# The first layer's fourth group of expert rows: from VectorE's sums to diagonal weights and TensorE

## The chip, the cores and the metric

The kernel runs on one core of one Trainium2 chip. The metric is device time in microseconds (us) of one execution; the time of a kernel is the median of its runs. A core has five engines that run side by side and meet at semaphores: TensorE (PE in the profile, matmuls; PEld is its weight load), VectorE (DVE), ScalarE (ACT), GpSimd (POOL) and SyncE (SP).

## The reference

A small language-model tower: token embedding, then layer 0 (four recurrent threads with a windowed attention, then a mixture of experts picked by product keys), then layer 1 (attention, and a second attention over the 16 best keys). 16 sequences of 512 tokens, width 128. The change lies in the last two lines of layer 0's mixture:

```python
s, idx = jax.lax.top_k(sub_scores, K)                 # 8 heads, two halves of a key, 8 best each
best_s, best_pos = jax.lax.top_k(all_scores, K)       # 8 best pairs of 64 in each head
indices = jnp.take_along_axis(all_idx, best_pos, axis=-1)
w_down = w_down_embed[indices]                        # 64 experts a token, rows of 128
w_up = w_up_embed[indices]
x = jnp.einsum('nd,nhkd->nhk', q_tok, w_down)         # 64 dot products a token
x = jax.nn.gelu(x)
vals = x * jax.nn.softmax(best_s, axis=-1)            # 64 weights a token
out = jnp.einsum('nhk,nhkd->nd', vals, w_up)          # the weighted sum of 64 rows
```

## The kernel before, in words

Layer 0 cuts the 512 steps into 64 tiles of 8 steps by 16 sequences, so a tile is 128 tokens, one to a partition. A token's 64 expert rows ("slots"; each holds 128 numbers of w_down and 128 of w_up) are gathered by 64 indirect DMAs of POOL a tile, one for each slot, into `rows`. The 64 slots are four groups of 16.

The work is a pipeline of rounds (66, of which 62 stand in a loop whose body holds two). Round n runs the eight recurrent steps and the window attention of tile n, the mixing, keys and expert indices of tile n-1, and the dot products, gelu, weights and weighted sum of tile n-2. Each engine has its own program, written out by hand in `round_`; the order in a round is the order of the code. An engine works strictly in that order.

- POOL: `gather(t)` waits for `idx_ready` (DVE's L931), then issues 64 gathers (L398). A group's first gather waits until the tile before no longer needs the group's rows: `group_added` for groups 0 to 2, `tile_added` for group 3. An embedding gather stands ahead of each tile's.
- DVE: the dot products of a group (`down`, L948) lie in the gaps of recurrent steps 1 to 7, two steps for a group (the last: step 7 alone). A group's first waits for its rows. Behind step 7 stand gelu, the weights `val` (L963) and, in `add_last_up`, the sum of group 3.
- ACT: for groups 0 to 2 `spread_weights` makes 16 matrices of 128x128 with the weights of a slot on the diagonal (L712). The matrices have two sets of 16, used in turn.
- PE: for groups 0 to 2 `add_up` waits for all 16 diagonals of the group and multiplies each with its 16 rows of w_up, all summed in one PSUM bank, `S[0]` (L552).
- DVE's closing add (L983) joins that bank to `h1` and signals `tile_added`. PE's `beat` of the next round (L463, L465) waits for it, as it writes the same bank; ahead of `beat` PE has recurrent step 0 of the next round (L448). DVE's L855 (`thr`) then reads what `beat` made.

In the tail of a round, group 3 thus goes another way than the other three: 16 instructions on DVE (15 x L979, one L977), in two accumulators in turn, `h1` and `h_odd`, then L981, which adds the two.

Of the kernel before, what the change touches and what calls it, by code (L numbers as in the profile page):

```python
# [23 lines left out]
P = 128  # L24
# [17 lines left out]
UP_GROUPS = 3  # L42
# [81 lines left out]
def layer0(nc, d, hidden):  # L124
# [3 lines left out]
    with ExitStack() as ctx:  # L128
# [93 lines left out]
        h_odd = sb("h_odd", [P, P])  # L222
# [148 lines left out]
        def _(pool):  # L371
# [17 lines left out]
            def gather(t, par):  # L389

                wait_apart(pool, (weights_in, LOADS), (idx_ready, t + 1))
                for g in range(GROUPS):
                    if at_least(t, 1):

                        wait_apart(pool, (weights_in, LOADS), (group_added, UP_GROUPS * (t - 1) + g + 1)
                                   if g < UP_GROUPS else (tile_added, t))
                    for j in range(g * GS, (g + 1) * GS):
                        pool.indirect_dma_start(out=rows[:, j, :], out_offset=None, in_=d["experts"],  # L398
                                                in_offset=bass.IndirectOffsetOnAxis(ap=idx[par][:, j:j + 1].bitcast(U32), axis=0)
                                                ).then_inc(rows_in[g], 16)  # L400
# [17 lines left out]
        def _(pe):  # L418
# [126 lines left out]
            def add_up(n, g, mixing):  # L545

                if mixing:
                    pe.wait_ge(key_top, 4 * (n + 1) + 2)
                pe.wait_ge(diag_ready, GS * (UP_GROUPS * n + g + 1))  # L550
                for j in range(GS):
                    m = pe.matmul(S[0][:, 0:P], weights_diag[g % 2][:, j, :], rows[:, g * GS + j, P:2 * P],  # L552
                                  start=(g == 0 and j == 0), stop=(g == UP_GROUPS - 1 and j == GS - 1))
                m.then_inc(group_added, 1)

            def round_(n, par, gru=True, inputs=True, mixing=True, experts=True):
# [45 lines left out]
                if experts:  # L602
                    add_up(n - 2, 2, mixing)

# [9 lines left out]
        def _(act):  # L614
# [91 lines left out]
            def spread_weights(n, g):  # L706

                act.wait_ge(val_ready, UP_GROUPS * n + g + 1)
                if g > 1 or at_least(n, 1):
                    act.wait_ge(group_added, UP_GROUPS * n + max(g - 1, 0))  # L710
                for j in range(g * GS, (g + 1) * GS):
                    nc.scalar.activation(weights_diag[g % 2][:, j % GS, :], ident[:, :], ACT.Copy, scale=val[:, j:j + 1]  # L712
                                         ).then_inc(diag_ready, 1)

            def round_(n, par, gru=True, inputs=True, mixing=True, experts=True):
# [51 lines left out]
                if experts:  # L767
                    gelu(n - 2, 3)

# [10 lines left out]
        def _(dve):  # L780
# [177 lines left out]
            def weigh(n, g, par):  # L958
# [5 lines left out]
                if g < UP_GROUPS:  # L964
                    m.then_inc(val_ready, 1)
                else:
                    own.then(m)

            def add_last_up(n, par):

                for j in range(UP_GROUPS * GS, SLOTS):
                    row, w = rows[:, j, P:2 * P], val[:, j:j + 1]
                    if j > UP_GROUPS * GS + 1:
                        own.wait_lag(1)
                    acc = h_odd if j % 2 else h1[par]
                    if j == UP_GROUPS * GS + 1:
                        own.mark(V.tensor_scalar(acc[:, :], row, w, None, ALU.mult))  # L977
                    else:
                        own.mark(V.scalar_tensor_tensor(acc[:, :], row, w, acc[:, :], ALU.mult, ALU.add))  # L979
                own.wait()  # L980
                own.then(V.tensor_tensor(h1[par][:, :], h1[par][:, :], h_odd[:, :], ALU.add))  # L981
                dve.wait_ge(group_added, UP_GROUPS * (n + 1))
# [8 lines left out]
            def round_(n, par, gru=True, inputs=True, mixing=True, experts=True):  # L991
# [62 lines left out]
                if experts:  # L1054
                    weigh(n - 2, 3, par)
                    add_last_up(n - 2, par)
# [907 lines left out]
```

## Time and profile before

| | us |
|---|---|
| median of 3 runs (lowest, highest) | 8068.59 (8060.89, 8069.78) |
| the profiled execution, its span | 8085.46, 8083.7 |
| busy PE, PEld | 6841.3 (85%), 5890.3 (73%) |
| busy DVE, ACT, POOL | 6194.3 (77%), 3775.3 (47%), 5222.4 (65%) |

The page of the profile first gives busy times and then 40 slices of the span; in these, the DMA engines move about 100 GB/s up to slice 27 and little after it, which is where layer 0 ends (its last gather starts 5516.2 us into the span). Groups of instructions follow, with the idle time ahead of them and what ended it. Busy PE is not PE at its peak, as matmuls are pipelined and run at one of two clocks. Since every engine works in its own order, a time between two of its instructions, and the reason of each wait, says more than a share of the span.

### The profile page before, as it was taken

To read this page: it belongs to the slowest core of one execution; us is meant where nothing else is said; L and a number is where in the kernel's file an instruction comes from.
4 is the path that set the end of the run, shared out by engine and by line. 5 is a ranking of instruction groups with operands and counts; after the bars stand their busy time and mean duration, and the time that the engine had idled before them with its cause. 6 is when DMAs were issued, how large, how long until landed. Compare 5 with 4: busy or idle time off the path is not lost. (4 is left out here: it accounts for less than half of the span.)

```text
span 8083.7 us, 152053 instructions
## 1 busy us (share of the span) xinstructions
PE 6841.3 (85%) x44352; PEld 5890.3 (73%) x44352; DVE 6194.3 (77%) x29017; ACT 3775.3 (47%) x10994; POOL 5222.4 (65%) x5147
## 2 busy tenths in 40 slices
PE   7878888788888888878788888855999999999999
PEld 6877777777787877777777787753666666666667
DVE  4777777777777777777777777763889888888886
ACT  3434444344444444444444443433666555565653
POOL 2777777777777777777777777774444444444443
PEclk7767777776776767777777677767999999999995
DMA  1333333333333333333333333332000000000000
GB/s 60 102 103 103 103 103 103 103 103 102 104 102 103 104 102 103 103 102 103 102 104 102 103 104 102 104 103 65 22 17 22 17 17 20 19 17 20 20 10 5
DMA packets 260996, 607.74 MB, mean 75 GB/s; under 512 B 75184, under 2 KB 110000, under 8 KB 260144
## 3 DMA queue, kind: packets, MB, share of 16 engines
q0 software_dynamic: 198656, 541.33, 22.8%
q1 hardware_dynamic: 61616, 59.07, 2.1%
q14 instruction: 553, 4.53, 0.2%
q8 instruction: 171, 2.80, 0.1%
HBM read 558.17 MB, written 8.39 MB: 70 GB/s over the span
## 5 line engine op out<-in xcount | busy, mean ns | idle before, releaser
L398 POOL DMA_INDIRECT rows<-experts_dram,idx_of x4096 | 4002.9, 977 | 1265.1 <-issue 1247.7
L1299 POOL TENSOR_TENSOR f_p<-f_s,f_e 128x512 f32<-128x512 f32 x512 | 639.9, 1269 | 1260.8 <-DVE f_s L1688 1066.2
L552 PE MATMUL S<-rows,weights_diag_of 128*128 128x128 f32 x6144 | 1032.7, 347 | 333.7 <-ACT weights_diag_of L712 328.3
L552 PEld LDWEIGHTS S<-rows,weights_diag_of 128*128 128x128 f32 x6144 | 1004.5, 260 | 360.1 <-ACT weights_diag_of L712 328.3
L948 DVE CUSTOM_DVE_ANT_0 rows<-rows,q_tok_of 128x128 f32<-128x128 f32 x4096 | 969.6, 286 | 367.5 <-DMA rows<-experts_dram,idx_of 366.7
L448 PEld LDWEIGHTS nr_bank<-h_t_of,w_hh 128*128 128x128 f32 x8192 | 1088.1, 213 | 213.7 <-DVE h_t_of L845 167.7
L448 PE MATMUL nr_bank<-h_t_of,w_hh 128*128 128x16 f32 x8192 | 1081.1, 275 | 137.3 <-DVE h_t_of L845 137.1
L712 ACT ACTIVATE weights_diag_of<-ident,val 128x128 f32<-128x128 f32 x3072 | 918.2, 389 | 30.3 <-DVE val L963 30.3
L448 PE MATMUL z_bank<-h_t_of,w_hh 128*128 128x16 f32 x4096 | 623.9, 286 | 0.0
L643 ACT ACTIVATE tr<-r_in 128x64 f32<-128x64 f32 x512 | 131.6, 257 | 1003.6 <-DVE r_in L826 1003.6
L448 PEld LDWEIGHTS z_bank<-h_t_of,w_hh 128*128 128x128 f32 x4096 | 589.9, 222 | 0.0
L1649 DVE TENSOR_REDUCE a_nmax<-SA 128x1 f32<-128x512 f32 x512 | 328.9, 684 | 313.2 <-PE SA L1413 312.5
L1471 PEld LDWEIGHTS FO<-v_f_seq,f_pt 128*128 128x128 f32 x4096 | 556.8, 211 | 0.4 <-issue 0.4
L1471 PE MATMUL FO<-v_f_seq,f_pt 128*128 128x17 f32 x4096 | 546.5, 267 | 0.0
L1436 PEld LDWEIGHTS TB<-ident,a_p 128*128 128x128 f32 x2048 | 221.3, 144 | 422.1 <-issue 384.9
L1597 ACT COPY a_pt<-TB 128x512 f32<-128x512 f32 x512 | 299.7, 585 | 439.0 <-PE TB L1436 435.5
L1603 ACT COPY f_pt<-TB 128x512 f32<-128x512 f32 x512 | 300.3, 587 | 314.5 <-PE TB L1446 313.6
L1611 ACT ACTIVATE a_p<-SA,a_nmax 128x512 f32<-128x512 f32 x512 | 355.1, 694 | 112.2 <-DVE a_nmax L1649 100.4
L1617 ACT ACTIVATE f_e<-SF,f_nmax 128x512 f32<-128x512 f32 x512 | 355.2, 694 | 106.6 <-DVE f_s L1680 106.5
L1671 DVE MAX8 top_a<-SF 128x8 f32<-128x512 f32 x512 | 330.2, 686 | 77.1 <-PE SF L1426 76.4
L1446 PE MATMUL TB<-ident,f_p 128*128 128x128 f32 x2048 | 359.1, 302 | 24.9 <-POOL f_p L1299 18.8
L1436 PE MATMUL TB<-ident,a_p 128*128 128x128 f32 x2048 | 345.7, 293 | 30.3 <-ACT a_pt L1597 22.2
(215 smaller groups left out, 14036.7 us busy)
## 6 DMA issues: line engine op xcount, KB each, us to landing
rows<-experts_dram,idx_of POOLq DMA_INDIRECT x4096
swapped_q<-raw_q SPq DMA_DIRECT2D x128, 128.0 KB, 2.0
swapped_k<-raw_k SPq DMA_DIRECT2D x128, 128.0 KB, 2.0
pe_rows<-pe_dram SPq DMA_DIRECT2D x64, 64.0 KB, 1.9
hidden<-h_of SPq DMA_DIRECT2D x64, 64.0 KB, 2.1
h_a_seq<-hidden SPq DMA_DIRECT2D x16, 256.0 KB, 2.8
out<-f_out SPq DMA_DIRECT2D x16, 256.0 KB, 2.3
emb<-tok_w_dram,tile_ids POOLq DMA_INDIRECT x64, 2.5
```

Source lines behind the costliest of these rows:

```text
L398: pool.indirect_dma_start(out=rows[:, j, :], out_offset=None, in_=d["experts"], in_offset=bass.IndirectOffsetOnAxis(ap=idx[par][:, j:j + 1 ...
L448: m = pe.matmul(out[:, k * B:(k + 1) * B], w_hh[:, c:c + P], prev[:, k, :], start=(k == 0 and g != 0), stop=True, skip_group_check=True)
L552: m = pe.matmul(S[0][:, 0:P], weights_diag[g % 2][:, j, :], rows[:, g * GS + j, P:2 * P], start=(g == 0 and j == 0), stop=(g == UP_GROUPS ...
L712: nc.scalar.activation(weights_diag[g % 2][:, j % GS, :], ident[:, :], ACT.Copy, scale=val[:, j:j + 1]).then_inc(diag_ready, 1)
L948: own.mark(V.tensor_tensor_reduce(row, row, q_tok[par][:, :], 1.0, 0.0, ALU.mult, ALU.add, xd[:, g * GS + j:g * GS + j + 1]))
L1299: pool.tensor_tensor(f_p[:, i % 2, e, :], f_s[:, i % 2, e, :], f_e[:, i % 2, e, :], ALU.mult).then_inc(f_probs, 1)
L1436: m = pe.transpose(TB[:, c * P:(c + 1) * P], a_p[:, e, c * P:(c + 1) * P], ident[:, :])
L1446: m = pe.transpose(TB[:, c * P:(c + 1) * P], f_p[:, i % 2, e, c * P:(c + 1) * P], ident[:, :])
L1471: m = pe.matmul(FO[:, at:at + HD + 1], f_pt[:, i % 2, e, k, :], v_f[par][:, k, 2 * p + e, :], start=(c == 0 and e == 0 and k == 0), stop=( ...
L1611: nc.scalar.activation(a_p[:, e, :], SA[:, e * T:(e + 1) * T], ACT.Exp, bias=a_nmax[:, e:e + 1], accum_out=a_sum[:, j % 2, 2 * c + e:2 * c ...
L1617: nc.scalar.activation(f_e[:, i % 2, e, :], SF[:, e * T:(e + 1) * T], ACT.Exp, bias=f_nmax[:, e:e + 1]).then_inc(f_exp, 1)
L1671: own.mark(V.max(top_a[:, e, :], SF[:, e * T:(e + 1) * T]))
```

## The change

Group 3 of a tile is treated like the other groups: `spread_weights` for it on ACT at the end of the round, `add_up` for it on PE right behind that of group 2, the sum of all 64 slots in `S[0]`. DVE keeps the closing add alone. The counts in the semaphores go by four groups instead of three. `h_odd` goes.

```diff
-UP_GROUPS = 3
-        h_odd = sb("h_odd", [P, P])
@@ POOL, gather
-                        wait_apart(pool, (weights_in, LOADS), (group_added, UP_GROUPS * (t - 1) + g + 1)
-                                   if g < UP_GROUPS else (tile_added, t))
+                        wait_apart(pool, (weights_in, LOADS), (group_added, GROUPS * (t - 1) + g + 1))
@@ PE, add_up
-                pe.wait_ge(diag_ready, GS * (UP_GROUPS * n + g + 1))
+                pe.wait_ge(diag_ready, GS * (GROUPS * n + g + 1))
                 for j in range(GS):
                     m = pe.matmul(S[0][:, 0:P], weights_diag[g % 2][:, j, :], rows[:, g * GS + j, P:2 * P],
-                                  start=(g == 0 and j == 0), stop=(g == UP_GROUPS - 1 and j == GS - 1))
+                                  start=(g == 0 and j == 0), stop=(g == GROUPS - 1 and j == GS - 1))
@@ PE, round_
                 if experts:
                     add_up(n - 2, 2, mixing)
+                    add_up(n - 2, 3, mixing)
@@ ACT, spread_weights and round_
-                act.wait_ge(val_ready, UP_GROUPS * n + g + 1)
+                act.wait_ge(val_ready, GROUPS * n + g + 1)
                 if g > 1 or at_least(n, 1):
-                    act.wait_ge(group_added, UP_GROUPS * n + max(g - 1, 0))
+                    act.wait_ge(group_added, GROUPS * n + max(g - 1, 0))
                 if experts:
                     gelu(n - 2, 3)
+                    spread_weights(n - 2, 3)
@@ DVE
-                if g < UP_GROUPS:
-                    m.then_inc(val_ready, 1)
-                else:
-                    own.then(m)
-
-            def add_last_up(n, par):
-
-                for j in range(UP_GROUPS * GS, SLOTS):
-                    row, w = rows[:, j, P:2 * P], val[:, j:j + 1]
-                    if j > UP_GROUPS * GS + 1:
-                        own.wait_lag(1)
-                    acc = h_odd if j % 2 else h1[par]
-                    if j == UP_GROUPS * GS + 1:
-                        own.mark(V.tensor_scalar(acc[:, :], row, w, None, ALU.mult))
-                    else:
-                        own.mark(V.scalar_tensor_tensor(acc[:, :], row, w, acc[:, :], ALU.mult, ALU.add))
-                own.wait()
-                own.then(V.tensor_tensor(h1[par][:, :], h1[par][:, :], h_odd[:, :], ALU.add))
-                dve.wait_ge(group_added, UP_GROUPS * (n + 1))
+                m.then_inc(val_ready, 1)
+
+            def add_ups(n, par):
+
+                dve.wait_ge(group_added, GROUPS * (n + 1))
                 V.tensor_tensor(h1[par][:, :], h1[par][:, :], S[0][:, 0:P], ALU.add).then_inc(tile_added, 1)
```

PE, from the last recurrent step of a round to `beat` of the next, inside the loop's body. L448 is a recurrent step, L552 the sum of a group, L463 and L465 are `beat`. Before:

```order
L448 MATMUL nr_bank<-h_t_of,w_hh 128x16 x8
L448 MATMUL z_bank<-h_t_of,w_hh 128x16 x4
L550 ISA
L552 MATMUL S<-rows,weights_diag_of 128x128 x16
L443 REGISTER_ALU
L448 MATMUL nr_bank<-h_t_of,w_hh 128x16 x8
L448 MATMUL z_bank<-h_t_of,w_hh 128x16 x4
L463 MATMUL S<-w_beat,h_t_of 128x128
```

And now, with line numbers three lower, as those of the changed kernel are:

```order
L445 MATMUL nr_bank<-h_t_of,w_hh 128x16 x8
L445 MATMUL z_bank<-h_t_of,w_hh 128x16 x4
L547 ISA
L549 MATMUL S<-rows,weights_diag_of 128x128 x16
L547 ISA
L549 MATMUL S<-rows,weights_diag_of 128x128 x16
L440 REGISTER_ALU
L445 MATMUL nr_bank<-h_t_of,w_hh 128x16 x8
L445 MATMUL z_bank<-h_t_of,w_hh 128x16 x4
L460 MATMUL S<-w_beat,h_t_of 128x128
```

A second set of 16 matmuls, with a wait of its own (the ISA row), now stands between group 2's and the next round's first recurrent step, which waited only for DVE's last recurrent result before.

DVE at the same place, from the weights of group 3 to the start of the next round. L963 makes `val`, L979 and L977 are the sums in two accumulators (rows that repeat are left out), L983 is the closing add, L826 the next round's first recurrent step. Before:

```order
L963 SCALAR_TENSOR_TENSOR val<-g,prob_of 128x16
L979 SCALAR_TENSOR_TENSOR h_of<-rows,val,h_of 128x128
L977 TENSOR_SCALAR h_odd<-rows,val 128x128
...
L981 TENSOR_TENSOR h_of<-h_of,h_odd 128x128
L982 REGISTER_ALU
L983 TENSOR_TENSOR h_of<-h_of,S 128x128
L75 ISA
```

And now:

```order
L962 SCALAR_TENSOR_TENSOR val<-g,prob_of 128x16
L968 TENSOR_TENSOR h_of<-h_of,S 128x128
L74 ISA
L823 REGISTER_ALU
L824 ISA
L825 TENSOR_TENSOR r_in<-nr_bank,x_gates_of 128x64
```

Between the weights and the closing add nothing is left on DVE; the add waits for PE's last matmul of group 3, and the next round stands behind the add.

## Rows read from the trace of the kernel before

**Rows 1.** The page's costliest groups: busy us, mean ns | idle before, releaser.

```profile
L398 POOL DMA_INDIRECT rows<-experts_dram,idx_of x4096 | 4002.9, 977 | 1265.1 <-issue 1247.7
```

**Rows 2.** All gathers (line 398): ns min/median/max, first and last start.

```profile
L398 POOL DMA_INDIRECT rows<-experts_dram,idx_of x4096: 942/947/3112, 149.7 to 5516.2; - x196
```

**Rows 3.** All index results (line 931), the same columns.

```profile
L931 DVE SCALAR_TENSOR_TENSOR idx_of<-row_i,row_j x64: 224/225/229, 148.7 to 5428.8; 128x64 int32<-128x64 f32 x64
```

**Rows 4.** DVE's timeline, two rounds: start, length, instruction [idle before <-releaser].

```profile
1321.69 0.23 DVE L931 SCALAR_TENSOR_TENSOR idx_of<-row_i,row_j 128x64 int32<-128x64 f32 x1
...
1348.87 0.22 DVE L832 SCALAR_TENSOR_TENSOR np<-tr,hn_b 128x64 f32<-128x64 f32 x1 [1.01 <-ACT tr L643]
...
1399.26 0.17 DVE L963 SCALAR_TENSOR_TENSOR val<-g,prob_of 128x16 f32<-128x16 f32 x1
...
1403.49 0.22 DVE L931 SCALAR_TENSOR_TENSOR idx_of<-row_i,row_j 128x64 int32<-128x64 f32 x1
...
1407.43 0.29 DVE L948 CUSTOM_DVE_ANT_0 rows<-rows,q_tok_of 128x128 f32<-128x128 f32 x1 [3.45 <-DMA rows<-experts_dram,idx_of]
...
1408.67 0.23 DVE L832 SCALAR_TENSOR_TENSOR np<-tr,hn_b 128x64 f32<-128x64 f32 x1
...
1431.06 0.29 DVE L948 CUSTOM_DVE_ANT_0 rows<-rows,q_tok_of 128x128 f32<-128x128 f32 x1 [3.02 <-DMA rows<-experts_dram,idx_of]
...
1488.96 0.23 DVE L931 SCALAR_TENSOR_TENSOR idx_of<-row_i,row_j 128x64 int32<-128x64 f32 x1
```

**Rows 5.** ACT's timeline in the same round: diagonals of group 2, then the tanh.

```profile
1399.47 4.79 ACT L712 ACTIVATE weights_diag_of<-ident,val 128x128 f32<-128x128 f32 x16 [0.45 <-DVE val L963]
...
1407.16 0.28 ACT L643 ACTIVATE tr<-r_in 128x64 f32<-128x64 f32 x1
```

**Rows 6.** DVE's timeline, index results two rounds apart.

```profile
4513.16 0.23 DVE L931 SCALAR_TENSOR_TENSOR idx_of<-row_i,row_j 128x64 int32<-128x64 f32 x1
...
4679.82 0.23 DVE L931 SCALAR_TENSOR_TENSOR idx_of<-row_i,row_j 128x64 int32<-128x64 f32 x1
```

**Rows 7.** DVE's timeline, two tails: across the loop's end, then inside its body.

```profile
1330.90 0.18 DVE L963 SCALAR_TENSOR_TENSOR val<-g,prob_of 128x16 f32<-128x16 f32 x1
...
1335.83 0.29 DVE L983 TENSOR_TENSOR h_of<-h_of,S 128x128 f32<-128x128 f32 x1
1339.80 0.23 DVE L826 TENSOR_TENSOR r_in<-nr_bank,x_gates_of 128x64 f32<-128x64 f32 x1 [3.69 <-remote]
...
1342.14 0.67 DVE L855 TENSOR_TENSOR thr<-S,x_tok_of 128x512 f32<-128x512 f32 x1
...
1413.85 0.17 DVE L963 SCALAR_TENSOR_TENSOR val<-g,prob_of 128x16 f32<-128x16 f32 x1
...
1422.96 0.69 DVE L855 TENSOR_TENSOR thr<-S,x_tok_of 128x512 f32<-128x512 f32 x1 [1.54 <-PE S L465]
```

**Rows 8.** PE's timeline: groups 1 and 2, a recurrent step, beat; a late group.

```profile
1389.28 3.74 PE L552 MATMUL S<-rows,weights_diag_of 128*128 128x128 f32 x32
1392.85 1.86 PE L448 MATMUL nr_bank<-h_t_of,w_hh 128*128 128x16 f32 x16
1394.55 1.04 PE L448 MATMUL z_bank<-h_t_of,w_hh 128*128 128x16 f32 x8
...
1404.31 6.53 PE L552 MATMUL S<-rows,weights_diag_of 128*128 128x128 f32 x32 [1.72 <-ACT weights_diag_of L712]
...
1419.17 0.77 PE L463 MATMUL S<-w_beat,h_t_of 128*128 128x128 f32 x2 [2.40 <-DVE h_of L983]
...
5468.36 5.48 PE L552 MATMUL S<-rows,weights_diag_of 128*128 128x128 f32 x32 [32.59 <-ACT weights_diag_of L712]
```

**Rows 9.** Busy us by stretch (PE PEld DVE ACT POOL), PE's granted clock, DMA share, GB/s.

```profile
1389.20:1392.90 3.70, 3.70 (x37) 3.70 (x35) 3.60 (x24) 1.15 (x4) 2.84 (x3) 1.00 0.36 105
1419.00:1423.00 4.00, 3.83 (x18) 3.87 (x19) 1.88 (x11) 0.66 (x3) 2.94 (x4) 0.50 0.41 115
```

**Rows 10.** POOL's timeline, the gather beneath the later of the two tails.

```profile
1416.78 2.31 POOL L398 DMA_INDIRECT rows<-experts_dram,idx_of  x1 [0.30 <-issue]
```

More of the change, by code:

```diff
@@ L1055, in round_ @@
                     weigh(n - 2, 3, par)
-                    add_last_up(n - 2, par)
+                    add_ups(n - 2, par)
                 own.wait()
```

## The prediction, made before the changed kernel had run

> **What bounds the kernel now.** The slices of the profile's page split the run in two: some 5,530 us in which POOL and the DMA engines work (the first layer) and 2,550 us in which they hardly do. The change lies in the first, so I read that one engine by engine, POOL first. The page's row of the gathers shows 4,096 of them, 64 for each of 64 tiles, and that the idle time ahead of them is almost all "issue": POOL waits for nobody [rows 1]. Seen one by one, a gather has a median of 947 ns [rows 2], and the issue gap ahead of each adds 1247.7/4096 = 0.30 us. So 64 gathers take 64 x 1.25 = 80 us, and the index results that DVE makes for each tile follow each other by (5428.8 - 148.7)/63 = 83.8 us [rows 3]. POOL sets the pace of the layer, and everything else has to fit in 83.8 us.
>
> What decides is therefore how much room the other engines have. I took the time from one index result to the next, the last thing that POOL needs of a round, and looked at where DVE waited for rows in between. From 1321.69 to 1403.49 it is 81.80, from 1403.49 to 1488.96 it is 85.47 [rows 4]. Inside the second stretch DVE waited 3.45 for the last group's rows and 3.02 for the next tile's first. Little of that is room. The instruction behind the first wait, L832 at 1408.67, also needs ACT's tanh, which ended at 1407.16 + 0.28 = 1407.44 [rows 5], so without the wait it comes 1.2 earlier, not 3.45. Behind the second stands the same L832; in the round before, where no rows were waited for, it waited 1.01 for ACT all the same [rows 4], so 2.0 are room. The path alone takes 81.80 and 85.47 - 3.2 = 82.3, mean 82.0. Two other rounds, 4513.16 to 4679.82, take 166.66 [rows 6], mean 83.3 with nothing taken off. I use the mean of the two pairs, 82.65: DVE's path is 83.8 - 82.65 = 1.15 us a round short of being the bound itself.
>
> **The change, part by part.** In the tail of each round it removes from DVE 15 L979, one L977 and L981. It adds 16 activations on ACT, 16 matmuls of 128x128 on PE (32 in the profile, which shows each twice), and DVE waits for these. On PE they stand ahead of the next round's first recurrent step, and all 16 wait until the sixteenth diagonal is ready (L550). I count from the end of val (L963) to the start of thr (L855) of the next round, where all three engines have met again.
>
> Before, there are two kinds of rounds, since the loop holds two. Inside the loop body: val ends at 1413.85 + 0.17 = 1414.02, thr starts at 1422.96: 8.94 us, PE's beat being last. Across the loop's end: val ends at 1331.08, the closing add starts at 1335.83, DVE's next instruction follows only at 1339.80, and thr starts at 1342.14: 11.06 us [rows 7].
>
> After: ACT starts 0.04 after val and needs 4.79 for 16 diagonals, and PE starts 0.05 after that (group 2 shows both: val ends at 1399.43, diagonals 1399.47 to 1404.26, matmuls from 1404.31) [rows 4, 5, 8]; 4.88 so far. The 32 matmuls take 3.74 where PE had been kept busy (2.4 GHz granted, 1.00), 6.53 after a gap of 1.72, and 5.48 after a gap of 32.59 [rows 8, 9]. Here PE will have stood for some 8 us, so I take 6.0, the middle of the two that had a gap. The last matmul ends 10.88 after val. From there
> - inside the body PE still has to do the recurrent step, 2.74 at the high clock (1392.85 to 1395.59), and beat, 16 x 3.74/32 = 1.87, so thr starts at 10.88 + 4.61 = 15.5: 6.6 later than before;
> - across the loop's end DVE adds (0.05), goes round (1339.80 - 1335.83 = 3.97) and needs 2.34 to thr, so 10.88 + 6.36 = 17.24: 6.2 later. PE's 4.61 fits beside it, and so does ACT's own way round the loop.
>
> Mean 6.4 us a round. The ends: with everything at 2.4 GHz (3.74) 13.2 and 15.0, so 4.3 and 3.9 later, mean 4.1. With everything at 1.2 GHz (0.50 granted in beat [rows 9]): matmuls 6.53, recurrent step twice 2.74, beat 1419.17 to 1422.96 = 3.8, so thr at 11.41 + 9.3 = 20.7, 11.8 and 9.6 later, mean 10.7.
>
> DVE's saved 5 us are inside these differences; nothing stands behind them on DVE that could start earlier. Costs I set to nothing: ACT is idle in the tail (its 16 activations lie only in this chain); the store of the finished rows starts some 6 us later but is needed a round later; POOL's wait for group 3 now hangs on the matmuls instead of the closing add, 48 gathers, some 60 us, behind them. If that cover went, POOL would stall by what is missing, and it has none of that now.
>
> **The gathers and the port.** One gather took 2.31 us instead of 0.95, and it ended as DVE's sums ended [rows 10]. Over all, mean less median is 977 - 947 = 30 ns, so at most 64 x 30 ns = 1.9 us a tile [rows 1, 2]. This gives POOL time back, but not to the sum as long as POOL has room to spare. The Trainium skill (SBUF — State Buffer, "Who interferes with whom") says that a DVE instruction with two SBUF inputs shuts out a GpSimd one that reads SBUF, whichever starts first holding the port pair to its end. By that rule the change frees POOL and speaks for a faster kernel; the row agrees with the rule, and what it would give is the second rival below.
>
> **The sum.** A round of DVE's path becomes 82.65 + 6.4 = 89.05, longer than POOL's 83.8, so POOL starts to wait for indices and the layer runs at 89.05: 5.25 a round more. 61 tails lie ahead of the last index that is made in a full round: 61 x 5.25 = 320. At the end, the last tile's sum comes 6 us later and its gathers start nearer to their indices by some 3: +3. The profiled execution took 8085.5 with a span of 8083.7; 323 more are 8408. The median of the runs is 17 below the profiled one, so 8068.6 + 323 = 8392, given as 8390. The second layer is untouched.
>
> **The rivals.**
> - PE stays at 1.2 GHz through the tail and the start of the round. For it: beat ran at 0.50 in the rows, after a gap. Against it: here beat comes behind 9 us of unbroken matmuls, and group 2's 6.53 for 32 is already less than beat's rate would make it, 32 x 3.8/16 = 7.6, so the clock rose before its end. The path is 83.3 + 10.7 = 94.0, +10.2 x 61 = 622: 8690. Everything at 2.4 GHz is the mirror of it: 82.0 + 4.1 = 86.1, +2.3 x 61 = 140: 8210.
> - Faster: POOL stays the bound and gets its port back. It needs the tail to grow by less than 1.15 us, which it would if matmuls followed diagonals one by one and the next round's step were not behind them; then the stretched gathers vanish, 64 x 1.4 (2.31 - 0.95) = 87 us: 7980. Against it stands the single wait for all 16 diagonals; 4.88 pass before PE starts, as much as all of DVE's work before.
> - No change: the waits for rows absorb everything. In one pair 3.45 + 3.02 are as large as 6.4, and someone who takes all of a wait for room gets 8069. Against it: ACT is late behind both waits (above), and DVE's path as taken above leaves 1.15 of a round, not 6.4.
> - The change is made as said: the order of the engines shows the group's diagonals, matmuls and add, and no sum left on DVE.
>
> **How the numbers follow.** Forecast 78%, its own range 8290 to 8490 (tail 5 to 8 us). PE slow 10%, PE fast all along 4%, faster 4%, no change 4%. A measurement here tells 0.2%, 16 us, from no change. Faster 0.04, within 0.2% 0.04, slower 0.92. The range for 8 in 10 is 8230 to 8570: it takes in most of the way to both ends of PE's clock and leaves out the two small cases of the other sign.
>
> **What would show it.** In the changed profile: gathers that wait for idx once a tile, some 4 us or more; index results 89 us apart; waits of DVE for rows gone; val to thr 15.5 and 17.2; 32 matmuls of the fourth group in 5.5 to 6.5 us after 4.8 of diagonals; no gather of over 2 us beneath the tail. The forecast is wrong if POOL still never waits, if PE's 32 matmuls take under 4 or the beat behind them over 3 us, or if DVE's path from thr to the indices, taken as unchanged, shortens or grows with PE's clock: the two kinds of pairs differ by 1.3 us a round, 80 us in all.

## The result, and the profile after

| | us |
|---|---|
| before, median of 4 runs beside the changed kernel | 8068.75 |
| changed, median of 4 runs (lowest, highest) | 8404.66 (8394.74, 8413.54) |
| ratio, 95% interval | 1.0418 (1.0400 to 1.0436) |
| span of the profiled execution, before and changed | 8083.7, 8392.9 |

The changed kernel takes 336 us more. The page of its profile, busy times and four of its costliest groups (busy us, mean ns | idle before, releaser):

```profile
span 8392.9 us, 156026 instructions
PE 6938.7 (83%) x46400; PEld 6011.9 (72%) x46400; DVE 5892.0 (70%) x27929; ACT 4078.6 (49%) x12018; POOL 5146.0 (61%) x5147
...
L395 POOL DMA_INDIRECT rows<-experts_dram,idx_of x4096 | 3925.6, 958 | 1644.7 <-issue 1254.9
L549 PE MATMUL S<-rows,weights_diag_of 128*128 128x128 f32 x8192 | 1422.6, 354 | 762.9 <-ACT weights_diag_of L710 762.9
...
L947 DVE CUSTOM_DVE_ANT_0 rows<-rows,q_tok_of 128x128 f32<-128x128 f32 x4096 | 969.8, 286 | 69.9 <-DMA rows<-experts_dram,idx_of 69.9
...
L968 DVE TENSOR_TENSOR h_of<-h_of,S 128x128 f32<-128x128 f32 x64 | 18.4, 288 | 736.1 <-PE S L549 736.1
```

DVE is busy for some 300 us less than before, and the kernel is slower: what DVE no longer sums, it now waits for. The closing add (L968) alone waits 736.1 us for PE. The gathers took 4002.9 us before [rows 1] and take 3925.6 now, and POOL's idle time ahead of them holds something new. All gathers and all index results, by line (ns min/median/max, first and last start; then what ended POOL's idle time, us and times):

```profile
L395 POOL DMA_INDIRECT rows<-experts_dram,idx_of x4096: 942/946/1422, 149.5 to 5819.8; - x196
...
  issue: 1254.9, 4037
  DVE idx_of L930: 389.7, 59
...
L930 DVE SCALAR_TENSOR_TENSOR idx_of<-row_i,row_j x64: 224/225/227, 148.5 to 5734.7; 128x64 int32<-128x64 f32 x64
```

POOL waits 59 times for DVE's index result, 389.7/59 = 6.6 us each; before, its whole wait for indices was 1265.1 - 1247.7 = 17.4 us [rows 1], ahead of the first tile. No gather is longer than 1.42 us; before one took 3.11 [rows 2]. Index results follow each other by (5734.7 - 148.5)/63 = 88.7 us, against 83.8 [rows 3].

The tails of two rounds, first across the loop's end, then inside its body. DVE's timeline (start, length, instruction [idle before <-releaser]):

```profile
1398.76 0.18 DVE L962 SCALAR_TENSOR_TENSOR val<-g,prob_of 128x16 f32<-128x16 f32 x1
1410.52 0.29 DVE L968 TENSOR_TENSOR h_of<-h_of,S 128x128 f32<-128x128 f32 x1 [11.58 <-PE S L549]
1414.17 0.22 DVE L825 TENSOR_TENSOR r_in<-nr_bank,x_gates_of 128x64 f32<-128x64 f32 x1 [3.37 <-remote]
...
1417.09 0.69 DVE L854 TENSOR_TENSOR thr<-S,x_tok_of 128x512 f32<-128x512 f32 x1 [0.47 <-PE S L462]
...
1487.60 0.17 DVE L962 SCALAR_TENSOR_TENSOR val<-g,prob_of 128x16 f32<-128x16 f32 x1
1499.31 0.29 DVE L968 TENSOR_TENSOR h_of<-h_of,S 128x128 f32<-128x128 f32 x1 [11.54 <-PE S L549]
...
1505.30 0.69 DVE L854 TENSOR_TENSOR thr<-S,x_tok_of 128x512 f32<-128x512 f32 x1 [1.92 <-PE S L462]
```

ACT and PE in the first of these tails:

```profile
1398.97 4.78 ACT L710 ACTIVATE weights_diag_of<-ident,val 128x128 f32<-128x128 f32 x16 [0.83 <-DVE val L962]
...
1403.80 6.68 PE L549 MATMUL S<-rows,weights_diag_of 128*128 128x128 f32 x32 [6.78 <-ACT weights_diag_of L710]
1410.70 1.95 PE L445 MATMUL nr_bank<-h_t_of,w_hh 128*128 128x16 f32 x16 [0.22 <-issue]
...
1413.58 0.78 PE L460 MATMUL S<-w_beat,h_t_of 128*128 128x128 f32 x2
```

The windows of the sums, of `beat`, and of a stretch in the middle of a round (busy us of PE PEld DVE ACT POOL, PE's granted clock, DMA share, GB/s):

```profile
1403.80:1410.50 6.70, 6.68 (x32) 6.49 (x32) 0.00 (x0) 0.00 (x0) 5.18 (x6) 0.55 0.40 116
1413.60:1416.80 3.20, 3.20 (x17) 3.20 (x18) 1.88 (x9) 0.66 (x3) 2.59 (x3) 0.53 0.42 122
1549.00:1554.00 5.00, 5.00 (x47) 5.00 (x47) 4.44 (x32) 3.86 (x16) 3.78 (x5) 1.00 0.37 105
```

From the end of val to the start of thr it is 18.15 and 17.53 us, against 11.06 and 8.94 for the two tails of [rows 7]. The three steps stand one behind the other: 16 diagonals (4.78), 32 matmuls (6.68, at a granted clock of 0.55, near the lower of the two levels, 1.2 GHz), then step and `beat`. DVE and ACT are idle in the window of the matmuls.

### The profile page after: what moved, and what is told of

Same layout as the page of the kernel before. It is cut to its first block and busy times, and to the rows that moved or that the text cites. A ratio compares the mean times of both kernels' runs of the same rounds, so it can differ in the third digit from the quotient of the medians.

```text
span 8392.9 us, 156026 instructions
## 1 busy us (share of the span) xinstructions
PE 6938.7 (83%) x46400; PEld 6011.9 (72%) x46400; DVE 5892.0 (70%) x27929; ACT 4078.6 (49%) x12018; POOL 5146.0 (61%) x5147
## 5 line engine op out<-in xcount | busy, mean ns | idle before, releaser
L395 POOL DMA_INDIRECT rows<-experts_dram,idx_of x4096 | 3925.6, 958 | 1644.7 <-issue 1254.9
L549 PE MATMUL S<-rows,weights_diag_of 128*128 128x128 f32 x8192 | 1422.6, 354 | 762.9 <-ACT weights_diag_of L710 762.9
L549 PEld LDWEIGHTS S<-rows,weights_diag_of 128*128 128x128 f32 x8192 | 1381.1, 267 | 805.5 <-ACT weights_diag_of L710 755.3
L710 ACT ACTIVATE weights_diag_of<-ident,val 128x128 f32<-128x128 f32 x4096 | 1223.8, 388 | 85.7 <-DVE val L962 85.7
L445 PEld LDWEIGHTS nr_bank<-h_t_of,w_hh 128*128 128x128 f32 x8192 | 995.8, 198 | 68.0 <-issue 45.2
L445 PE MATMUL nr_bank<-h_t_of,w_hh 128*128 128x16 f32 x8192 | 985.0, 262 | 20.1 <-DVE h_t_of L844 11.1
L445 PE MATMUL z_bank<-h_t_of,w_hh 128*128 128x16 f32 x4096 | 554.6, 268 | 0.0
L968 DVE TENSOR_TENSOR h_of<-h_of,S 128x128 f32<-128x128 f32 x64 | 18.4, 288 | 736.1 <-PE S L549 736.1
L445 PEld LDWEIGHTS z_bank<-h_t_of,w_hh 128*128 128x128 f32 x4096 | 518.6, 198 | 0.0
L831 DVE SCALAR_TENSOR_TENSOR np<-tr,hn_b 128x64 f32<-128x64 f32 x512 | 116.7, 228 | 403.7 <-ACT tr L641 398.9
```

The lines of the kernel that those rows point to most:

```text
L445: m = pe.matmul(out[:, k * B:(k + 1) * B], w_hh[:, c:c + P], prev[:, k, :], start=(k == 0 and g != 0), stop=True, skip_group_check=True)
```

## The experiments

The theory: the change lengthens the chain val, diagonals, matmuls, step, beat, thr in the tail of each round, on a path of DVE that had about a microsecond of room below POOL's pace. The rivals: PE's added work costs as such; PE's clock does; POOL's port sets the time. The table sums up all runs. "Pace" is (last index start - first)/63 from the row of all index results. The last three columns are means over the 47 rounds of tiles 8 to 54, read from the starts of val, the closing add and thr in each kernel's timeline; the last two add up to a round. Pace and these columns come from the one profiled execution of a kernel, which need not lie at the median: most are within 18 us of it, but those of "one by one" (8070.22) and "longer tail, 5" (8073.83) are 34 and 36 us below, the fastest of their kernels.

| kernel | median us | ratio to before (95%) | pace | val to add | val to thr | thr to next val |
|---|---|---|---|---|---|---|
| before | 8068.75 | 1 | 83.8 | 4.9 | 10.1 | 73.8 |
| changed | 8404.66 | 1.0418 (1.0400 to 1.0436) | 88.7 | 11.7 | 18.0 | 71.0 |
| one by one | 8104.15 | 1.0040 (1.0023 to 1.0057) | 83.9 | 6.2 | 13.0 | 71.0 |
| PE kept busy | 8334.89 | 1.0310 (1.0278 to 1.0341) | 87.8 | 9.2 | 16.7 | 71.4 |
| no sums | 7996.5 | 0.9915 (0.9889 to 0.9941) | 82.7 | 0.3 | 6.4 | 76.5 |
| one-input fillers | 8017.15 | 0.9933 (0.9908 to 0.9958) | 82.7 | 4.9 | 10.0 | 72.9 |
| longer tail, 20 | 8370.9 | 1.0371 (1.0329 to 1.0412) | 88.3 | 11.5 | 16.7 | 72.0 |
| longer tail, 5 | 8109.98 | 1.0043 (1.0028 to 1.0059) | 83.8 | 6.6 | 12.4 | 71.6 |
| sums in idle time | 8428.9 | 1.0434 (1.0414 to 1.0454) | 88.8 | 11.6 | 18.1 | 71.2 |
| step first | 8278.44 | 1.0264 (1.0224 to 1.0303) | 86.7 | 11.3 | 15.5 | 71.5 |
| one by one, step first | 8050.85 | 0.9982 (0.9965 to 0.9999) | 83.4 | 7.7 | 12.0 | 71.5 |
| the same, add later | 8046.71 | 0.9979 (0.9961 to 0.9997) | 82.8 | 8.2 | 11.4 | 71.6 |
| half of group 3 | 8050.68 | 0.9964 (0.9951 to 0.9978) | 83.0 | 5.9 | 10.6 | 72.6 |

The means hide that there are two kinds of tails, inside the loop's body and across its end. For five kernels, over the same rounds (inside, across), with PE's granted clock in `beat`:

| kernel | val to thr | `beat` (clock) |
|---|---|---|
| before | 9.1, 11.2 | 3.75 (0.50), 3.78 (0.50) |
| changed | 17.4, 18.6 | 3.36 (0.59), 3.55 (0.55) |
| one by one | 10.6, 15.5 | 2.03 (1.00), 3.58 (0.54) |
| PE kept busy | 14.2, 19.4 | 2.23 (0.94), 3.66 (0.52) |
| step first | 13.9, 17.2 | 2.02 (1.00), 2.05 (1.00) |

### Is it the chain, or PE's work?

The changed kernel, with waits for single diagonals in group 3:

```diff
-                pe.wait_ge(diag_ready, GS * (GROUPS * n + g + 1))
+                if g < GROUPS - 1:
+                    pe.wait_ge(diag_ready, GS * (GROUPS * n + g + 1))
                 for j in range(GS):
+                    if g == GROUPS - 1:
+                        pe.wait_ge(diag_ready, GS * (GROUPS * n + g) + j + 1)
```

> The changed kernel, but in group 3 each of TensorE's sixteen pairs of matmuls waits for its own diagonal and not for all sixteen (ScalarE makes them at about 0.3 us apiece, 4.78 us in all). Theory A: the +336 us are the added chain in the tail of a round, val, then sixteen diagonals, then sixteen accumulating pairs of matmuls, one after the other. Laid side by side the accumulation ends soon after the last diagonal, at val + about 7.2 us and not val + 11.5 us as in the changed kernel, so a round loses about 4.3 us: 8405 - 61 x 4.3 = about 8143 us. Rival B: what costs is TensorE's added matmuls as work (it is at 83% of the span); their number is unchanged, so the time stays at about 8405 us.

Measured 8104.15: 301 us of the 336 are gone, with the same matmuls, activations and DVE instructions. Theory A holds, rival B falls. PE's timeline, across the loop's end and then inside its body:

```profile
1326.03 5.54 PE L552 MATMUL S<-rows,weights_diag_of 128*128 128x128 f32 x32 [2.23 <-ACT weights_diag_of L713]
1334.20 1.95 PE L445 MATMUL nr_bank<-h_t_of,w_hh 128*128 128x16 f32 x16 [2.62 <-issue]
...
1411.69 5.47 PE L552 MATMUL S<-rows,weights_diag_of 128*128 128x128 f32 x32 [2.41 <-ACT weights_diag_of L713]
1416.99 1.86 PE L445 MATMUL nr_bank<-h_t_of,w_hh 128*128 128x16 f32 x16
```

The matmuls now lie beside the diagonals; val to add falls from 11.7 to 6.2, more than expected. Of the 5.5 us, 5.0 reach thr, but not evenly: 6.7 inside the body, where `beat` now runs at 1.00, and 3.2 across the loop's end. There PE now idles 2.62 us ("issue") between the last matmul and the next round's step, and `beat` behind it takes 3.58 us at 0.54; in the changed kernel the same place shows an idle time of 0.22. That PE's long wait for diagonals hides it there is argued, not shown.

The second way to take a link out: PE makes the next round's step ahead of group 3.

```diff
                 if experts:
                     add_up(n - 2, 2, mixing)
+                if gru and not (isinstance(n, int) and n == TILES - 1):
+                    gru_step(n + 1, 0, odd)
+                if experts:
                     add_up(n - 2, 3, mixing)
```

(and `round_` no longer begins with that step, but for round 0).

> The changed kernel, but TensorE computes the first step of the next round's GRU ahead of group 3's matmuls and not behind them (the step does not need them; in the kernel before it stood where VectorE's sums hid it). Theory A: the tail val, diagonals, group 3, step, beat is one chain, so a link taken out of it counts: inside the loop's body r_in starts 0.3 us and not 1.7 us behind the closing add, and the beat 2.7 us earlier; across the loop's end VectorE waits 3.4 to 3.7 us for nothing on TensorE anyway, so little is won there. About 1 to 1.5 us per round: 8405 - 61 x 1.25 = about 8330 us. Rival B: the step is not on the path, since VectorE's r_in waits for other things too: 8405 us.

Measured 8278.44, 126 us below the changed kernel; 75 were expected. The step is on the path, so rival B falls. Val to thr falls by 2.4 us, close to the 2.74 of a step [rows 8], but that is no price of the step alone: it falls by 3.5 inside the body and by 1.4 across the loop's end, and `beat` now runs at 1.00 in both, 1.3 to 1.5 us shorter. The rest of a round grows by 0.5.

Both edits together:

> Both together: group 3's matmuls wait one by one for their diagonals, and the next round's first step stands ahead of them. The one-by-one kernel had rounds of 81.6 and 85.6 us in turn, the longer one with 2.6 us in which TensorE waits for instructions behind the loop's end. Theory A: the step ahead takes about 1.4 us from the first and 1.7 us from the second, so VectorE's path is about 82 us and GpSimd's 82.87 us (as in the two kernels without the sums) sets the pace: 8077 - 61 x 1.1 = about 8010 us, 0.8% faster than before. Rival B: the idle stretch behind the loop's end moves with the work and TensorE's clock stays low behind it, so that VectorE's path stays at 83.5 us or more: 8060 us or more.

Measured 8050.85, between the two and nearer to B. The edits don't add up: with the step ahead, PE comes to group 3 later (some 1.5 us behind val, 0.5 without it), and val to add grows from 6.2 back to 7.7 us; val to thr falls by 1.0 only, where about 1.5 was expected, and thr to val grows by 0.5. A round takes 83.4 us, 0.7 above the 82.7 that POOL takes by itself in the kernels without the sums, below.

### Is it PE's clock?

The changed kernel with 24 more matmuls while ScalarE makes the diagonals:

```diff
                     add_up(n - 2, 2, mixing)
+                    if gru:
+                        pe.wait_ge(ao_ready, n + 1)
+                        for j in range(24):
+                            pe.matmul(S[2][:, 0:P], ident[:, :], ident[:, :], start=True, stop=True, skip_group_check=True)
                     add_up(n - 2, 3, mixing)
```

> The changed kernel, with 24 matmuls added per round that multiply two constant tiles into a PSUM tile that is free then, placed between group 2 and group 3, so that TensorE works while ScalarE makes group 3's diagonals. Their result is read by nobody. Theory A: the 32 matmuls of group 3 take 6.68 us and the beat and step behind them are slow because the granted clock is at the lower of its two levels after an idle stretch of 6.8 us; with the stretch filled they take about 3.7 us, as group 2's 32 did in the kernel before, and a round loses about 3 to 4 us: about 8200 us. Rival B: TensorE's amount of work is what costs; then more work can only make it slower, 8405 us or more (up to 24 x 0.06 = 1.4 us per round, about 8500 us).

Measured 8334.89: 70 us below the changed kernel, where 200 were expected. More work on PE (the 24 take some 5.5 us a round, and not the 1.4 expected) made the kernel faster, so rival B falls, but theory A is only half right. PE's timeline behind the loop's end, and the windows of group 3 and of what follows; then the same inside the body:

```profile
1393.39 3.84 PE L549 MATMUL S<-rows,weights_diag_of 128*128 128x128 f32 x32 [1.34 <-ACT weights_diag_of L714]
1399.19 3.29 PE L445 MATMUL nr_bank<-h_t_of,w_hh 128*128 128x16 f32 x16 [1.96 <-issue]
...
1393.30:1397.20 3.90, 3.81 (x32) 3.65 (x32) 0.00 (x0) 0.04 (x1) 2.99 (x4) 1.00 0.39 112
1399.20:1411.00 11.80, 11.80 (x57) 11.80 (x58) 4.72 (x24) 0.77 (x3) 9.04 (x10) 0.51 0.38 108
...
1485.92 3.84 PE L549 MATMUL S<-rows,weights_diag_of 128*128 128x128 f32 x32 [1.55 <-ACT weights_diag_of L714]
1489.59 1.86 PE L445 MATMUL nr_bank<-h_t_of,w_hh 128*128 128x16 f32 x16
...
1489.80:1494.20 4.40, 4.40 (x41) 4.40 (x41) 2.10 (x10) 0.66 (x3) 3.33 (x4) 1.00 0.44 130
```

Here the group's 32 matmuls do run at 1.00 in 3.84 us, as expected. Across the loop's end the clock then falls to 0.51 behind an idle stretch of only 1.96 us, for the step and `beat`: what was won in the sums is paid back at once. Inside the body there is no such stretch, step and `beat` run at 1.00, and the gain stays. Val to add falls by 2.5 us on average; val to thr falls by 3.2 inside the body and grows by 0.8 across the loop's end, 1.2 less in the mean.

### Where is the bound without the change?

The kernel before without its sums, and with one-input instructions in their place:

```diff
-                for j in range(UP_GROUPS * GS, SLOTS):
...
-                own.then(V.tensor_tensor(h1[par][:, :], h1[par][:, :], h_odd[:, :], ALU.add))
+                for j in range(14):
+                    own.then(V.bn_stats(filler[:, :], ident[:, :]))
```

(the diff is that of the second; the first has no line in place of the sums).

> The kernel before without the sixteen weighted sums of group 3 on VectorE and without anything in their place: group 3's sixteen rows are not added (this part of the computation is left out). Theory A: in the kernel before, GpSimd's issue of gathers sets the pace; stretched gathers lie beneath VectorE's two-input sums, so without the sums the round falls to GpSimd's own 80.5 + 2.2 = 82.7 us at most: about 8000 us. Rival B: VectorE was the bound, and 61 x about 4.7 us of sums go: about 7780 us. Rival C: neither, the pace is set elsewhere: 8069 us.

> The kernel before, its sixteen weighted sums of group 3 replaced by fourteen one-input instructions on a constant tile that take VectorE about the same time (about 0.33 us each, 4.6 us in all); group 3's sixteen rows are not added (this part of the computation is left out). It holds VectorE's path as long as before and takes away the sums' second input. Theory A: the gathers of 2 to 3 us that lie beneath the sums are stretched by the two-input sums themselves; with one-input instructions no gather is above 2 us, and with GpSimd setting the pace a round goes to about 82.7 us: about 8000 us. Rival B: the stretch has nothing to do with the form of VectorE's instruction, or stretched gathers cost nothing: 8069 us.

Measured 7996.5 and 8017.15, nearest to theory A in both. Without any DVE time for group 3 the pace is 82.7 us; with all of it, but with one input, it is 82.7 too. So POOL sets it, and DVE's 4.9 us in the tail cost nothing in the pace. Of the one-input kernel, all gathers and what ended POOL's idle time:

```profile
L399 POOL DMA_INDIRECT rows<-experts_dram,idx_of x4096: 942/947/1432, 146.5 to 5441.7; - x196
...
  issue: 1247.7, 4095
  DVE idx_of L932: 17.4, 1
```

The longest gather falls from 3.11 [rows 2] to 1.43 us, though DVE is busy as long at the same place, and the pace falls from 83.8 to 82.7. The stretched gathers come from the form of DVE's instruction. What in the form does it isn't told apart: the fillers have one input and also write only 6 numbers a partition, where a sum writes 128.

How much room did DVE's path have? The kernel before with 20, and with 5, one-input instructions ahead of the sums:

```diff
+                for j in range(20):
+                    own.then(V.bn_stats(filler[:, :], ident[:, :]))
                 for j in range(UP_GROUPS * GS, SLOTS):
```

> The kernel before, with 20 one-input instructions on a constant tile added on VectorE between the last val of a round and the sixteen sums (about 0.33 us each, 6.6 us in all); their result is read by nobody. It lengthens VectorE's tail as the change does, without touching TensorE, and so measures how far VectorE's path was from being the bound. Theory A (the prediction's number): that path was 82.65 us per round, so it becomes 89.25, 5.3 us above the 83.97 us of the kernel before: 8077 + 61 x 5.3 = about 8400 us. Theory B (the prediction's number was too high, and the tail of the changed kernel grew by more than it said, 7.85 us and not 6.4): the path was 81.05 us, becomes 87.65: 8077 + 61 x 3.7 = about 8300 us. Rival C: VectorE's waits for rows are all room that a longer tail eats first (some 2.6 us a round and more): below 8250 us.

> The kernel before, with 5 one-input instructions on a constant tile (about 0.33 us each, 1.65 us in all) on VectorE between the last val and the sums; their result is read by nobody. With 20 of them (6.56 us) a round took 88.63 us, so VectorE's path without them is 82.1 us. Theory A: that path has 1.9 us of room below GpSimd's 83.97 us, so 1.65 us more, 83.7 us, changes nothing: about 8067 us, and VectorE waits less for rows. Rival B: there is no room, VectorE's path and GpSimd's are one loop and every us counts: 8067 + 61 x 1.65 = about 8168 us. Between them, if the path is 82.65 us as the prediction had it: 8067 + 61 x 0.3 = about 8087 us.

With 20 of them (11.46 - 4.89 = 6.57 us) the median is 304 us above before, 5.0 a round: 1.6 of the 6.57 were room. It is nearest to theory A; rival C, below 8250, falls. With 5 of them (1.67 us) the result is between the theories: the median of seven runs is 37 us above before, 0.6 a round, so 1.1 of 1.67 were room; the profiled execution, at 8073.8 the fastest of the seven, has POOL waiting for indices once and no loss at all. So the medians say 1.1 to 1.6 us. The profiled executions say more: a round goes from 73.81 + 10.13 = 83.94 to 71.98 + 16.70 = 88.68 us, 4.74 for 6.57, which leaves 1.8, and none of the 1.67 shows. Room of 1.1 to 1.8 us is what the runs give, and no single number. Thus DVE alone, with no more on PE or ACT, gives nine tenths of the slowdown if its tail grows by 6.57 us.

Do stretched gathers matter when POOL waits anyway? The changed kernel, with sixteen two-input sums in DVE's idle time:

```diff
             def add_ups(n, par):

+                dve.wait_ge(val_ready, GROUPS * (n + 1))
+                for j in range(3 * GS, SLOTS):
+                    if j > 3 * GS + 1:
+                        own.wait_lag(1)
+                    own.mark(V.scalar_tensor_tensor(unread[j % 2][:, :], rows[:, j, P:2 * P], val[:, j:j + 1],
+                                                    ident[:, :], ALU.mult, ALU.add))
+                own.wait()
```

> The changed kernel, with sixteen two-input sums per round put back on VectorE in the stretch in which it waits for TensorE's group 3 (they read the same rows and write tiles that nobody reads; GpSimd's wait for group 3's rows is then for the closing add). Theory A: the two-input sums stretch the gathers beneath them again (gathers of 2 to 3 us), but GpSimd waits 6.4 us a round for the indices in the changed kernel, so that this costs nothing: about 8405 us. Rival B: stretched gathers delay a round wherever they lie: 8405 + 61 x 1.1 = about 8470 us.

The sums are read by nobody, and POOL's wait for group 3's rows is for the closing add again. Measured 8428.9, nearer to A. The gathers are long again, up to 3.11 us, and POOL still waits for indices 59 times:

```profile
L397 POOL DMA_INDIRECT rows<-experts_dram,idx_of x4096: 942/946/3112, 147.6 to 5828.1; - x196
...
  issue: 1248.4, 4036
  DVE idx_of L932: 316.6, 59
```

The stretch came out of POOL's wait (389.7 us in the changed kernel, 316.6 here). The pace grew by 0.15 us, some 9 of the 24 us, and the ratios' intervals overlap. The rest need not come from the sums: from the last tile's closing add to the end, which is the second layer, untouched, the profiled execution took 2580 us at a granted clock of 0.91, against 2555 at 0.92 in the changed kernel.

### Can the diagonals be made to pay?

Two kernels built on both edits above. In the first DVE takes the closing add behind the next round's first step (and rounds 2 and 3 stand ahead of the loop):

```diff
                 step(0)
+                if experts and at_least(n, 3):
+                    add_ups(n - 3, odd)
                 if mixing:
...
                     weigh(n - 2, 3, par)
+                if isinstance(n, int) and n == TILES + 1:
                     add_ups(n - 2, par)
```

> As the kernel with one-by-one waits and the step ahead, and also VectorE takes the closing add of a round only behind the first step of the next round, so that it works on that step while TensorE finishes group 3. Theory A: of the tail, val to the next r_in, nothing but VectorE's own work is left; its path falls to about 78 to 80 us and GpSimd's 82.87 us per round is the bound: about 8000 us, and VectorE waits for rows again. Rival B: the beat, which needs the closing add, moves behind by a step and takes the place of the wait removed (thr waits longer): the time is that of the kernel without this edit, or above it.

In the second PE sums only eight of group 3's rows, and DVE the other eight meanwhile:

```diff
+ON_PE = SLOTS - 8
...
-                for j in range(g * GS, (g + 1) * GS):
+                for j in range(g * GS, min((g + 1) * GS, ON_PE)):
                     nc.scalar.activation(...)
...
```

(PE's loop is cut in the same way, and DVE sums the other eight rows as the kernel before did its sixteen.)

> As the kernel with one-by-one waits and the step ahead, but only eight of group 3's rows go through diagonals and TensorE; the other eight are summed by VectorE in the stretch in which it would wait. Theory A: the tail, val to the closing add, falls from 7.6 and 8.5 us to about 5 us (eight diagonals 2.4 us, eight pairs of matmuls behind them; VectorE's eight sums 2.5 us beside them), so VectorE's path is about 80.5 us; GpSimd sets the pace with 82.87 us and some stretched gathers, 82.9 to 83.5 us a round: 8010 to 8045 us, faster than the kernel before by 0.3 to 0.7%. Rival B: TensorE's clock falls elsewhere in the round as its rest gets shorter, and VectorE's path stays above 83 us: 8050 us or more.

Measured 8046.71 and 8050.68, faster than before by 0.21% and 0.36%, whose intervals overlap. In the first, the pace is POOL's, as theory A said; but its time is also that of the kernel without this edit, 8050.85, as rival B said, and thr now waits 171.6 us for `beat` in all, where it waited 6.8. The last rows are of its waits from 1000 to 5000 us (total, times, longest):

```profile
L938 DVE SCALAR_TENSOR_TENSOR idx_of<-row_i,row_j x64: 224/225/226, 151.9 to 5370.3; 128x64 int32<-128x64 f32 x64
...
DVE rows L955 <- DMA rows<-experts_dram,idx_of: 91.8, 49, 3.5
POOL rows L397 <- DVE idx_of L938: 3.0, 2, 1.5
```

(5370.3 - 151.9)/63 = 82.8, and DVE waits for rows again, POOL hardly for indices. The time is still some 47 us above the 8000 expected, for which the kernel without sums stood. About 4 are at the start, the first index being at 151.9 and not 148.4; what follows the index of tile 62 took 2692 us in the kernel without sums and 2745 here. Most of that lies in the second layer, whose code is the same: 2524 us at a granted clock of 0.94 there, 2570 at 0.92 here. Differences of 0.2 to 0.4% between kernels are no larger than this. The half kernel has a tail of 5.9 where about 5 was forecast, and a pace of 83.0 where 82.9 to 83.5 was; its time is 6 above theory A's 8045 and just within rival B's 8050 or more. Its second layer took 2578.

## Why the prediction was right in its sum, and where two of its terms were off

- **POOL sets the pace before, at 83.8 us.** Shown: the kernels without two-input sums run at 82.7, with 0.3 us of DVE's tail or with 4.9.
- **A stretched gather costs POOL at most 1.9 us a tile, and that gain goes to nobody.** Both hold. The pace falls by 1.1 us once the sums have one input, and in the changed kernel that POOL time turns into waiting. The Trainium skill (SBUF — State Buffer, "Who interferes with whom") has a DVE instruction with two SBUF inputs shut out GpSimd's SBUF reads; the one-input kernel agrees, 3.11 us against 1.43 for the longest gather. The dot products don't bear it out: they too read two tiles of SBUF, and no gather beneath one took over 1.08 us.
- **DVE's path has 1.15 us of room.** The longer tails showed 1.1 to 1.6 by the medians and 1.8 by the rounds of the profiled execution.
- **The tail grows by 6.4 us.** This term was too small: val to thr grew by 17.97 - 10.13 = 7.84. The diagonals' 4.88 were right (val's end at 1398.94 to PE's start at 1403.80 is 4.86). The matmuls took 6.68 where 6.0 was taken, and `beat`, priced at the high clock's 1.87, ran at 0.53 and took some 3.5 (1413.58 to 1417.06). "PE's 4.61 fits beside it" across the loop's end also failed: thr waits 0.47 us for PE there. The prediction had reckoned that PE's clock would be back when the sums end. It wasn't, and a `beat` of over 3 us was named as a sign that the forecast is wrong. Its own rows of before had `beat` at 0.50 and 3.8 us [rows 8, 9].
- **The rest of the round stays at 72.65 (82.65 less the tail's 10.0).** This term was too large: thr to val is 70.99 in the changed kernel, 1.7 less. The prediction named this step as one that could move with PE's clock, and it did. The longer-tail kernel hints at the parts: with a long tail, and PE's work as before, the rest of a round is 71.98. By it, 0.7 of the 1.7 was misread from the rows of before, and 1.0 goes with PE's changed work. The split isn't firm, as with five fillers, and the same work on PE, the rest is 71.56. The 1.0 lies in rounds of one kind, 73.00 against 70.95; the others take 70.91 and 71.04. In these rounds the 16 matmuls that weight the attention's values, half way through, differ. The longer-tail kernel, their row and its window, then the changed kernel's row:

```profile
1546.88 3.45 PE L519 MATMUL S<-p_t,v_tok 128*128 128x128 f32 x16
...
1546.90:1550.10 3.20, 3.20 (x17) 3.20 (x17) 3.03 (x20) 0.67 (x3) 2.55 (x3) 0.51 0.38 100
```

```profile
1551.07 1.95 PE L515 MATMUL S<-p_t,v_tok 128*128 128x128 f32 x16
```

They are slow (over 2.5 us) in 22 of the 47 rounds of the longer-tail kernel, all of one kind of round; in 22 of 47 before; in 3 of 47 in the changed kernel, where the window around them shows 1.00. Why stays open. It isn't that a long wait of PE in the tail draws the low clock there: in the longer-tail kernel PE waits some 9.7 us ahead of `beat`, which runs at 0.50, and the attention's matmuls are slow all the same; with five fillers `beat` runs at 0.50 to 0.52, and they are slow in 4 of 47.

The two errors, +1.4 in the tail and -1.7 in the rest, nearly cancel: 17.97 + 70.99 = 88.96 from val to val, where 89.05 was forecast, and 309 us between the profiled executions, where 323 was. So close a hit is in part luck: by the prediction's own sum, the tail's error alone gives 61 x (82.65 + 7.84 - 83.8) + 3 = 411 us more, some 8480, and the rest's alone some 8290, the two ends of the forecast's own range. The likeliest case came about for the reason given, one chain in the tail of each round, but two of its sizes were wrong in opposite ways, and two signs named for a wrong forecast were there: the slow `beat`, and a path from thr to the indices that shortened. "PE slow" was right for the sums and `beat` and wrong as a case: the tail took 18.0 and not 20.7, and the rest of the round got shorter. "All waits for rows are room" fell with the longer tails. The reason given for "faster" was borne out: matmuls that follow the diagonals one by one and a step out of the way bring the kernel to 8050.85, and an add behind that step puts POOL's pace in the lead again, though at no clear gain in time. But POOL's gain from its port was put at 87 us, and 0.2 to 0.4% was had.

## What to carry to other kernels

Moving work from one engine to two others that stand idle at that moment makes a kernel slower where the moved work becomes a chain of three engines at a point where all of them meet: add up the chain from signal to signal, not the engines' shares. Before pricing it, look for the wait that covers a whole batch; letting the consumer follow the producer piece by piece was worth 301 us here, without any work removed. And where an engine runs at one of two clocks, don't price one stretch at one level and leave the others alone: the same `beat` ran at 0.50 before and at 1.00 with the step first, and an idle gap behind the loop's end was enough to lose what a filler had won.

## What the runs showed of the hardware

- A busy filler doesn't simply keep PE's clock up: with PE busy through the diagonals the sums ran at 1.00, and across the loop's end a gap of 1.96 us was then followed by 11.8 us at 0.51. Inside the body, without a gap, step and `beat` stayed at 1.00.
- PE has idle time of its own behind a loop's end, 2.62 us in the one-by-one kernel, that doesn't show where PE had waited long ahead of it (0.22 in the changed kernel); inside the body the one-by-one kernel has none. DVE's, 3.37 us in the changed kernel, stands there whether it waited before or not.
- Gathers are stretched beneath DVE's sixteen two-input sums, not beneath its dot products, which also read two tiles: the one-input kernel has all 4,096 of these, and no gather above 1.43 us; beneath a dot product none above 1.08.
- The same code takes longer where PE's granted clock is lower in an execution: the second layer took 2543 us at 0.93 in the one-by-one kernel and 2580 at 0.91 in that with sums in idle time. The nine runs of the one-by-one kernel go from 8070 us, at 0.825 over the whole run, to 8131, at 0.816.
